# A transformer layer with experts: the last dense group in two halves, and expert rows of two groups added in later steps

**Trace summary.** One profiled execution on the slowest core, in us unless ns is written; L12 is line 12 of the kernel. 1 busy time (PEld: TensorE's weight loads), 2 busy tenths in 40 slices (PEclk: granted clock), 3 DMA queues, 4 the chain that ended last, 5 costly groups with the idle time before them and its releaser, 6 DMA issues.

```text
span 437.3 us, 11634 instructions
## 1 busy us (share of the span) xinstructions
PE 383.4 (88%) x3605; PEld 333.3 (76%) x3606; DVE 365.9 (84%) x977; ACT 277.7 (64%) x649; POOL 183.8 (42%) x203
## 2 busy tenths in 40 slices
PE   1851877969999999999999999899997979897896
PEld 1751436959999999999999999899983847583763
DVE  7857885777999899989998999898988789859973
ACT  2577315786867768777777777667776563836322
POOL 4460004445555767666665765766721000000010
PEclk9995555998999999999999999999999989898989
DMA  8790014453666666665656565645513412303401
GB/s 232 213 337 1 1 55 143 150 166 113 167 190 179 178 211 176 181 179 168 203 165 192 171 177 180 176 158 173 176 28 92 127 24 86 84 13 85 121 25 48
DMA packets 56307, 60.64 MB, mean 139 GB/s; under 512 B 22734, under 2 KB 43858, under 8 KB 56144
## 3 DMA queue, kind: packets, MB, share of 16 engines
q1 hardware_dynamic: 50864, 51.14, 39.7%
q0 software_dynamic: 4544, 8.86, 6.7%
q10 hardware_dynamic: 864, 0.20, 0.2%
HBM read 49.82 MB, written 10.81 MB: 139 GB/s over the span
## 4 chain that ended last, share of the span: by engine, by line
PE 68%; DVE 19%; issue 7%; ACT 2%; DMA 2%; POOL 1%; SPq 0%; DVEq 0%; ACTq 0%; POOLq 0%
PE bank L1262 15%; PE bank L1279 13%; PE bank L1269 10%; PE bank L1194 6%; PE bank L1292 5%; PE bank L1165 4%; PE bank L1230 4%; PE bank L1303 2%; DVE rsum L742 2%; PE bank L1253 2%; DVE x_sb L804 2%; DVE xn_sb L484 2%; PE bank L1243 1%; DMA xsb<-scratch_xn,token 1%; DVE stA L474 1%
## 5 line engine op out<-in xcount | busy, mean ns | idle before, releaser
L440 POOL DMA_INDIRECT scratch_ys<-ysb,pair x71 | 74.3, 1046 | 79.8 <-ACT ysb L1029 69.5
L433 POOL DMA_INDIRECT xsb<-scratch_xn,token x71 | 72.3, 1019 | 58.6 <-DVE token L606 35.3
L1262 PE MATMUL bank<-xsT,w_sb 128*128 128x128 f32 x568 | 80.2, 285 | 4.3 <-ACT xsT L1023 4.3
L1262 PEld LDWEIGHTS bank<-xsT,w_sb 128*128 128x128 f32 x568 | 70.6, 195 | 8.2 <-ACT xsT L1023 4.8
L1279 PE MATMUL bank<-w_sb,inter 128*128 x568 | 75.5, 276 | 1.5 <-ACT ysb L1029 0.9
L1279 PEld LDWEIGHTS bank<-w_sb,inter 128*128 128x128 f32 x568 | 69.0, 192 | 2.3 <-issue 2.1
L1269 PE MATMUL bank<-xsT,w_sb 128*128 128x128 f32 x426 | 60.6, 279 | 0.0
L1269 PEld LDWEIGHTS bank<-xsT,w_sb 128*128 128x128 f32 x426 | 54.6, 196 | 0.0
L1015 ACT ACTIVATE act<-bank 64x128 f32<-64x128 f32 x71 | 19.1, 269 | 39.5 <-PE bank L1262 37.4
L783 DVE TENSOR_TENSOR inter<-bank,act 128x384 f32<-128x384 f32 x71 | 39.6, 558 | 3.0 <-ACT xsT L1023 0.7
L422 POOL TENSOR_TENSOR ve<-mv,eps_sb 128x2 f32<-128x2 f32 x16 | 4.4, 275 | 86.8 <-DVE mv L759 86.8
(11 more groups left out here) (164 smaller groups left out, 773.4 us busy)
## 6 DMA issues: line engine op xcount, KB each, us to landing
w_sb<-in_w SPq DMA_DIRECT2D x71, 448.0 KB
w_sb<-scratch_ys SPq DMA_DIRECT2D x16, 256.0 KB, 3.2
scratch_xn<-xn_sb SPq DMA_DIRECT2D x8, 256.0 KB, 4.3
w_sb<-in_w SPq DMA_DIRECT2D x1, 2048.0 KB, 9.0
out_dram<-x_sb SPq DMA_DIRECT2D x8, 256.0 KB, 2.8
scratch_turned<-on SPq DMA_DIRECT2D x15, 128.0 KB
outT<-scratch_turned SPq DMA_DIRECT2D x60, 32.0 KB
xsb<-scratch_xn,token POOLq DMA_INDIRECT x71
```

Source lines behind the costliest of these rows:

```text
L433: nc.gpsimd.indirect_dma_start(xsb[:, j % 3, :], None, xn, bass.IndirectOffsetOnAxis(ap=token[:, j:j + 1], axis=0)).then_inc(slots_in[j % ...
L440: nc.gpsimd.indirect_dma_start(ys, bass.IndirectOffsetOnAxis(ap=pair[:, j:j + 1], axis=0), ysb[:, j % 3, :], None, bounds_check=2 * NTOK - ...
L1262: last = nc.tensor.matmul(h1_bank[i % 3][:, c * P:(c + 1) * P], w13_sb[:, i % 3, c * P:(c + 1) * P], xsT[:, p, :], start=True, stop=True)
```

**Timings so far.**

| | us |
|---|---|
| time, median of 3 runs | 438.38 (438.05 to 439.38) |
| profiled execution, its own time | 439.12 |
| its span | 437.3 |
| busy PE (TensorE matmul) | 383.4 (88%) |
| busy DVE (VectorE) | 365.9 (84%) |
| busy ACT (ScalarE) | 277.7 (64%) |
| busy POOL (GpSimd) | 183.8 (42%) |

**Task.**

```python
x = L0_attn_x                                    # (16, 256, 128): 16 batches, 4096 tokens
xn = layernorm(x)
# dense branch: attention in a window of 32, 16 heads of 8, 4 key heads
h   = layernorm(xn) * g1 + b1
out = windowed_attention(rope(h @ Wq + bq), rope(h @ Wk + bk), h @ Wv + bv)
x1  = xn + (out @ Wo + bo)
h2  = layernorm(x1) * g2 + b2
dense = x1 + gelu(h2 @ Wf1 + bf1) @ Wf2 + bf2    # 128 -> 512 -> 128
# expert branch: 8 experts, two per token, 128 -> 448 -> 128
g = routed_weights(xn @ gate_w.T)
experts = sum over the two experts e of g[e] * ((silu(xn @ w1[e].T) * (xn @ w3[e].T)) @ w2[e].T)
return x + dense + experts
```

**Modification.** The feed-forward of group 7 becomes two entries, 7 (tiles 28 and 29) and 8 (tiles 30 and 31), each with its own up product, Gelu, down product, finish and store. The expert rows of group 3 move from step 15 to step 16, those of group 4 within step 16 from place 2 to place 4, and those of group 5 from step 16 to step 18, so that three groups' rows are added there. The finish of group 6 moves within step 18 from place 4 to place 2. The finishes of 7 and 8 wait for all expert rows.

```diff
-         (MSTEPS + 6, 4): (7, (0, 1)), (MSTEPS + 6, 5): (7, (2, 3))}
+         (MSTEPS + 6, 4): (7, range(FC)), (MSTEPS + 6, 5): (8, range(FC))}
 DOWN_AT = {...
-           (MSTEPS + 5, 6): 6, (MSTEPS + 6, 6): 7}
+           (MSTEPS + 5, 6): 6, (MSTEPS + 6, 6): (7, 8)}
 FINISH_AT = {...
-             (MSTEPS + 6, 4): 6, (MSTEPS + 6, 6): 7}
-EXPERTS_AT = {(MSTEPS + 1, 4): (0,), (MSTEPS + 2, 1): (1,), (MSTEPS + 2, 5): (2,), (MSTEPS + 3, 4): (3,), (MSTEPS + 4, 2): (4,),
-              (MSTEPS + 4, 4): (5,), (MSTEPS + 6, 4): (6, 7)}
+             (MSTEPS + 6, 2): 6, (MSTEPS + 6, 6): (7, 8)}
+EXPERTS_AT = {(MSTEPS + 1, 4): (0,), (MSTEPS + 2, 1): (1,), (MSTEPS + 2, 5): (2,), (MSTEPS + 4, 4): (3, 4),
+              (MSTEPS + 6, 4): (5, 6, 7)}
+def tiles_of(i):
+    return range(4 * i, 4 * i + 4) if i < 7 else range(2 * i + 14, 2 * i + 16)
...
             regroup_first = {0: MSTEPS - 1, 1: MSTEPS, 2: MSTEPS + 1, 4: MSTEPS + 2}
-            for i in range(GROUPS_A):
+            for i in range(GROUPS_A + 1):
                 if i in regroup_first:
                     store_values(regroup_first[i])
                     load_heads(regroup_first[i])
-                sp.wait_ge(second_added, i + 1)
+                sp.wait_ge(second_added, min(i + 1, GROUPS_A))
                 if i + 4 < GROUPS_A:
                     load_pairs(i + 4)
                 sp.wait_ge(ff_added, i + 1)
-                sp.dma_start(ov[:, 4 * i:4 * i + 4, :], x_sb[:, 4 * i:4 * i + 4, :]).then_inc(stored, 16)
+                tiles = slice(tiles_of(i)[0], tiles_of(i)[-1] + 1)
+                sp.dma_start(ov[:, tiles, :], x_sb[:, tiles, :]).then_inc(stored, 16)
...
             def finish(i):
-                group = slice(4 * i, 4 * i + 4)
+                tiles = tiles_of(i)
+                group = slice(tiles[0], tiles[-1] + 1)
                 dve.wait_ge(down_psum, i + 1)
-                dve.wait_ge(resid_ready, i + 1)
+                dve.wait_ge(resid_ready, min(i + 1, GROUPS_A))
+                if i >= 7:
+                    dve.wait_ge(second_added, GROUPS_A)
...
             def up(i, chunks=range(FC)):
-                pe.wait_ge(h2T_ready, 2 * i + 2)
+                tiles = tiles_of(i)
+                pe.wait_ge(h2T_ready, tiles[-1] // 2 + 1)
...
-                    nc.tensor.matmul(bank[4 + c % 2], wf1_sb[:, c * P:(c + 1) * P], h2T_sb[:, i * 512:(i + 1) * 512],
+                    nc.tensor.matmul(bank[4 + c % 2][:, 0:len(tiles) * P], wf1_sb[:, c * P:(c + 1) * P],
+                                     h2T_sb[:, tiles[0] * P:(tiles[-1] + 1) * P],
                                      start=True, stop=True).then_inc(up_psum, 1)
```

More of the change, by code:

```diff
@@ L63, with several @@
          (MSTEPS + 4, 3): (6, (0, 1)), (MSTEPS + 4, 6): (6, (2, 3)),
-         (MSTEPS + 6, 4): (7, (0, 1)), (MSTEPS + 6, 5): (7, (2, 3))}
+         (MSTEPS + 6, 4): (7, range(FC)), (MSTEPS + 6, 5): (8, range(FC))}
 DOWN_AT = {(MSTEPS, 3): 0, (MSTEPS, 5): 1, (MSTEPS + 1, 5): 2, (MSTEPS + 2, 3): 3, (MSTEPS + 2, 5): 4, (MSTEPS + 4, 0): 5,
-           (MSTEPS + 5, 6): 6, (MSTEPS + 6, 6): 7}
+           (MSTEPS + 5, 6): 6, (MSTEPS + 6, 6): (7, 8)}
 FINISH_AT = {(MSTEPS, 5): 0, (MSTEPS + 1, 2): 1, (MSTEPS + 1, 5): 2, (MSTEPS + 2, 4): 3, (MSTEPS + 3, 1): 4, (MSTEPS + 4, 4): 5,
-             (MSTEPS + 6, 4): 6, (MSTEPS + 6, 6): 7}
-EXPERTS_AT = {(MSTEPS + 1, 4): (0,), (MSTEPS + 2, 1): (1,), (MSTEPS + 2, 5): (2,), (MSTEPS + 3, 4): (3,), (MSTEPS + 4, 2): (4,),
-              (MSTEPS + 4, 4): (5,), (MSTEPS + 6, 4): (6, 7)}
+             (MSTEPS + 6, 2): 6, (MSTEPS + 6, 6): (7, 8)}
+EXPERTS_AT = {(MSTEPS + 1, 4): (0,), (MSTEPS + 2, 1): (1,), (MSTEPS + 2, 5): (2,), (MSTEPS + 4, 4): (3, 4),
+              (MSTEPS + 6, 4): (5, 6, 7)}
 RESID_AT = {(MSTEPS, 0): 4, (MSTEPS + 2, 0): 5, (MSTEPS + 4, 0): 6, (MSTEPS + 5, 6): 7}
+def several(i):
+    return i if isinstance(i, tuple) else (i,)
+def tiles_of(i):
+    return range(4 * i, 4 * i + 4) if i < 7 else range(2 * i + 14, 2 * i + 16)
 def layer(nc, x, wqkv, bqkv, wo, bo, g1, b1, g2, b2, wf1, bf1, wf2, bf2, gate, w13, w2,
@@ L380, in _ @@
                 sp.wait_ge(ff_added, i + 1)
-                sp.dma_start(ov[:, 4 * i:4 * i + 4, :], x_sb[:, 4 * i:4 * i + 4, :]).then_inc(stored, 16)
-            sp.wait_ge(stored, 16 * GROUPS_A)
+                tiles = slice(tiles_of(i)[0], tiles_of(i)[-1] + 1)
+                sp.dma_start(ov[:, tiles, :], x_sb[:, tiles, :]).then_inc(stored, 16)
+            sp.wait_ge(stored, 16 * (GROUPS_A + 1))
         @block.gpsimd
@@ L810, in finish @@
             def finish(i):
-                group = slice(4 * i, 4 * i + 4)
+                tiles = tiles_of(i)
+                group = slice(tiles[0], tiles[-1] + 1)
                 dve.wait_ge(down_psum, i + 1)
-                dve.wait_ge(resid_ready, i + 1)
-                nc.vector.tensor_tensor(x_sb[:, group, :], bank[6 + i % 2].rearrange("p (t d) -> p t d", t=4),
+                dve.wait_ge(resid_ready, min(i + 1, GROUPS_A))
+                if i >= 7:
+                    dve.wait_ge(second_added, GROUPS_A)
+                nc.vector.tensor_tensor(x_sb[:, group, :], bank[6 + i % 2][:, 0:len(tiles) * D].rearrange("p (t d) -> p t d", d=D),
                                         x_sb[:, group, :], ALU.add).then_inc(ff_added, 1)
@@ L859, in tail @@
                         resid(RESID_AT[k, i])
-                    if (k, i) in FINISH_AT:
-                        finish(FINISH_AT[k, i])
+                    for group in several(FINISH_AT.get((k, i), ())):
+                        finish(group)
                     if (k, i) in EXPERTS_AT:
@@ L1037, in gelu @@
                         act.wait_ge(down_psum, i - 3)
-                    nc.scalar.activation(gT[i % 4][:, c, :], bank[4 + c % 2], ACT.Gelu, bias=cols_sb[:, 4 + c:5 + c]
+                    n = len(tiles_of(i)) * P
+                    nc.scalar.activation(gT[i % 4][:, c, 0:n], bank[4 + c % 2][:, 0:n], ACT.Gelu, bias=cols_sb[:, 4 + c:5 + c]
                                          ).then_inc(gelu_ready, 1)
@@ L1300, in down @@
                     pe.wait_ge(y_ready, USED)
-                for t in range(4):
+                for t in range(len(tiles_of(i))):
                     for c in range(FC):
@@ L1349, in tail @@
                         up(*UP_AT[k, i])
-                    if (k, i) in DOWN_AT:
-                        down(DOWN_AT[k, i])
+                    for group in several(DOWN_AT.get((k, i), ())):
+                        down(group)
                 if exists(k):
```

**Estimate beforehand.** The prediction took the kernel to be bound by a chain through batch 14's norm, store, reload and projection: 7.6 us later there, less 1.5 at the end, about 6 us net; predicted 444.4 us, range 441.5 to 446.8.

**Effect.** Run time went up by 1.8%.

The changed kernel takes 447.59 us (444.64 to 448.82, median of 9 runs) against 439.09 us (437.21 to 439.38, 10 runs) of the kernel before beside it. The ratio is 1.0185, with a 95% interval from 1.0158 to 1.0211: about 8.1 us slower (0.0185 x 439.09; the two medians differ by 8.5 us). The forecast was 444.4 us with an upper bound of 446.8 us, so the direction was right and the time lies above the range. The profiled execution took 447.38 us.

What follows compares the result with a forecast made beforehand.

Steps and rivals of the forecast that it cites:

- this hold and its path to the projection: SyncE, waiting for group 3's rows until near 413.9, issues batch 14's store near 415.3; projection near 421.2 instead of 413.55.
- store and reload at 5.92 us: Batch 14, from the store's issue on SyncE (407.63) to TensorE's projection (413.55): 5.92 us before the change.
- SyncE's 1.5 us of issuing: On SyncE between group 3's rows and batch 14's store: issuing the pair loads and group 3's store takes 1.5 us.
- what follows was to move as it was, or absorb up to a couple of us: After batch 14's projection: attention halves, two residuals and last h2 all hang on it; at most a couple of us absorbed.
- the gain of the halves: Kernel end: first half needs no wait for last h2, last store half as large; despite 7.0 us of rows, 1.5 us gained.
- 7.6 - 1.5: Net loss: projection of batch 14 some 7.6 us later, less 1.5 us gained at the end, about 6 us.

**Why the prediction was right in direction and too low in size.**

**The main cause** of the 8.1 us is that batch 14's attention output is stored and reloaded by SyncE behind a wait that the change made late. SyncE's program is in order; the reload stands behind the loop iteration of dense group 3, which waits for group 3's expert rows on VectorE. The change moved those rows from step 15 to step 16, after batch 14's norm. Put ahead of that iteration, with everything else of the change kept, the reload made the kernel 436.53 us (ratio 0.9926) instead of 447.59. And moving group 3's rows alone, in the kernel before, gave 448.39 us (ratio 1.0196). The prediction named this hold and its path to the projection, and this step held: the store of batch 14 was issued at 414.41 us instead of 407.63. The prediction had 415.3: VectorE came to the moved rows sooner than that allowed for, and they ended at 412.89 us instead of 413.9. This error of 0.9 us went the other way and hid part of what follows; that is luck.

**The step that failed first: store and reload at 5.92 us.** The prediction added the old 5.92 us from the store's issue to the projection to the new issue time. It counted SyncE's 1.5 us of issuing ahead of it, but not the traffic just issued: two loads of expert rows and the store of group 3, 768 KB. In the changed kernel these 5.92 us were 7.70 (422.11 - 414.41): the 128 KB write took 3.29 us instead of 1.70. With store and reload of batch 14 issued ahead of these three transfers the write took 1.69 us again, and the kernel 444.75 us.

**The step that failed second: what follows was to move as it was, or absorb up to a couple of us.** It grew instead, from 10.58 to 12.11 us between the projection and the last transposition of h2. TensorE had stood idle for 10.2 us, the granted clock had fallen from 1.00 to 0.50 (2.4 to 1.2 GHz), and the projection took 1.22 us instead of 0.71. The Trainium skill describes this ("TensorE: Matmul & The Clock Gate", "HAM oscillation — how this bites in real kernels"): a wait for a DMA can throttle TensorE so that the products behind it start slow. The trace agrees for projection and attention: together they took 4.48 us instead of 2.43, and what lies behind them 7.63 instead of 8.15. Filling the gap with products that nobody reads, in the kernel that issues batch 14's store and reload behind the wait but ahead of the three transfers, shortened that stretch from 13.20 to 10.51 us and the kernel from 444.75 to 440.98 us, so the clock is shown as a cause in that kernel. In the changed kernel itself the same filling gave 448.52 us: there the write took 4.98 us, the gap outlasted the products by 3.35 us, and the clock fell during the attention all the same. So how much of the 1.53 us is the clock's was not separated in that kernel.

**The end of the kernel: right, a little low.** The prediction took 1.5 us as the gain of the halves; from the last transposition to the end it is 1.89 us (13.17 to 11.28). The 7.0 us of expert rows on VectorE held the first half's finish until 442.00, but the last finish, at 442.79, waited for TensorE. With the reload in time the whole change is worth 439.07 - 436.53 = 2.5 us.

**The sum.** Predicted: 7.6 - 1.5, about 6 us. Measured marks: 8.56 up to the projection (6.78 + 1.60 + 0.18), 1.53 behind it, -1.89 at the end: 8.2 us. Against the forecast, store and reload were 1.78 us longer (1.60 + 0.18) and what follows 1.53; the store left 0.9 us sooner and the end gained 0.4 us more. The kernel before, at 439.09 us in the runs beside, was also 0.7 us above the 438.38 that the forecast started from. The two missed terms, 1.78 and 1.53, are together as large as the miss of 3.2 us (447.59 - 444.4); the other differences nearly cancel.

**What to carry to other kernels.**

When work is moved to a later place on one engine, look up everything that an in-order queue issues behind the wait for that work, not only what uses its result. A delayed transfer is not worth its old duration: if the delay puts it right behind other traffic of its queue, or leaves TensorE idle ahead of its next products, price both from rows where that happens. And a loss of this kind can be one line of order: here the reload one iteration earlier turned 8 us lost into 2.5 us gained.

**What was not expected of the hardware.**

- A write of 128 KB took 1.69 to 1.70 us on a free queue, 3.20 and 3.29 us in two kernels right behind 768 KB of transfers, and 4.98 us in a third with the same transfers ahead. In the third, one packet of instructions took an estimated 1.5 us of one DMA engine meanwhile (1.3% of 16 engines in 7.1 us), which may be why; no run tests it.
- TensorE's granted clock also fell some us after a gap that was filled but for 1.1 us, and over: at 421 us, with the projection and part of the attention done at 1.00. The kernel before shows a like fall, without a long gap (0.81 us ahead of the projection), at the up product of group 6:

```profile
414.30:415.90 1.60, 1.60 (x16) 1.60 (x15) 1.56 (x6) 0.00 (x0) 0.00 (x0) 0.99 0.59 169
415.90:417.00 1.10, 1.10 (x3) 0.58 (x3) 1.06 (x4) 0.00 (x0) 0.00 (x0) 0.50 0.00 0
```
